# Layer 0 of a four-layer image kernel: half batches in place of batches, and sums of two score tiles added by a DMA before the column sum

### Which function is being tuned?

```python
q = (xf @ Wq.T).reshape(B, L, H, KD).transpose(0, 2, 1, 3)
k = (xf @ Wk.T * SCALING).reshape(B, L, H, KD).transpose(0, 2, 1, 3)
vr = (xf @ Wv.T).reshape(B, L, H, HD).transpose(0, 2, 1, 3)
qr = theta_shift(q, sin_q, cos_q)
kr = theta_shift(k, sin_k[None, None], cos_k[None, None])
qk = jnp.einsum('bhqd,bhkd->bhqk', qr, kr) * mask[None]
den = jnp.clip(jax.lax.stop_gradient(jnp.abs(qk)).sum(-1, keepdims=True), 1.0, 50000.0)
qk = qk / den
out = jnp.einsum('bhqk,bhkd->bhqd', qk, vr).transpose(0, 2, 1, 3)
mu = out.mean(-1, keepdims=True)
var = out.var(-1, keepdims=True)
out = (out - mu) / jnp.sqrt(var + LN_EPS) * ln_g + ln_b
out = jax.nn.gelu(out.reshape(B, L, H * HD), approximate=False)
out = out @ Wo.T
```

### What does the change do?

- **Half batches.** The loop goes over 16 half images (four heads each, 16 quads). The q, k and v of the next half, the variance of the half before and the output projection are no longer at the head of an image; `layer0_fill` puts them one by one behind the scores of set quads, ahead of the weighing.
- **Pair sums.** GpSimd issues an accumulating DMA, SBUF to SBUF, that adds the sizes of an odd quad to those of the even one, 1 MB a pair. The matrix of ones then runs once a pair, on the sum, three pairs late. `sizes` has five slots in place of two, `probs` two in place of three.
- **Signals.** Fills signal their first bank, and VectorE works on that bank while the second is filled.
- **Tables.** The rotation tables shrink to one of 126 columns, read with overlapping rows; the query's scale is split into a part in the decay table and a part by row, which GpSimd multiplies on. The decay table is loaded behind the first image, and only the first quad of each half waits for its part.
- The norm is written over `xT`, and x is read once more for the residual.

Lines taken away are left out below.

```diff
+    turn = np.tile(angle, P // HD)[:, None] * np.arange(2 * SIDE - 1, dtype=f)[None, :]
+    c["rot_table"] = np.concatenate([np.cos(turn), np.sin(turn) * sign], 1).astype(f)
     decay = np.log(1.0 - 2.0 ** (-2.0 - 5.0 * np.arange(NH) / NH))
...
+    by_col = HD ** -0.5 / np.sqrt(line)
+    c["decay"] = (np.exp(d[:, None] * decay[None, :, None, None]) * by_col[None, :, None, :]).reshape(P, NH * MASKW).astype(f)
+    by_row = np.repeat(1.0 / np.sqrt(line), HD, 0).reshape(HALVES, P, SIDE)
+    c["row_scale"] = by_row.transpose(1, 0, 2).reshape(P, HALVES * SIDE).astype(f)
...
+QUADS = 2 * NT
+HALF_BATCHES = HALVES * B
+
+
+def layer0_fill(H, n):
+
+
+    b, g = H // HALVES, H % HALVES
+    if n == 9 and g == 0 and b + 1 < B:
+        return [("gn", b + 1)]
+    if n == (1 if g else 13) and b > 0:
+        return [("out", b - 1, g)]
+    late = 2 * g
+    names = {1 + late: [("q", H + 1)], 3 + late: [("k", H + 1)], 5 + late: [("var", H - 1)], 7 + late: [("v", H + 1)]}.get(n, [])
+    return [name for name in names if 0 <= name[1] < HALF_BATCHES]
...
         O = L.sb("O", [P, HALVES, T])
         D = L.sb("D", [P, HALVES, T])
...
+            (norm.group_mean[:, :], A["group_mean"]), (head_mean[:, :], A["head_mean"]),
+            (table[:, :], A["rot_table"]), (row_scale[:, :, :].rearrange("p g r -> p (g r)"), A["row_scale"]),
             (ln_g[:, :], A["L0_ln_g"]), (ln_b[:, :], A["L0_ln_b"]),
...
+        def turned(k, a):
+
+            t = table[:, k * (2 * SIDE - 1) + a * SIDE // 2:(k + 1) * (2 * SIDE - 1)]
+            return bass.AP(t.tensor, t.offset, [t.ap[0], [1, SIDE // 2], [1, SIDE]])
+
+        HALVED = ("q", "k", "var", "out")
...
+        def slot(N):
+
+            return N // 2 % 3 if N % 2 == 0 else 3 + N // 2 % 2
+
+        def pair_added(eng, p):
+            eng.wait_ge(added[p % 3], 16 * (p // 3 + 1))
+
...
+                def load(b):
+                    sp.dma_start(norm.x(b)[:, :, :], x[b, :, :, :]).then_inc(norm.loaded[b % 2], 16)
+
+                load(0)
+                for g in range(HALVES):
+                    sp.dma_start(decay[:, 4 * g:4 * g + 4, :].rearrange("p h n -> p (h n)"),
+                                 A["decay"][:, 4 * g * MASKW:4 * (g + 1) * MASKW]).then_inc(decay_loaded[g], 16)
+                load(1)
+                for b in range(B + 1):
+                    if b > 0 and b + 1 < B:
+                        ring.is_full(sp, ("v", 2 * b - 1))
+                        load(b + 1)
...
+                def fill(name):
+                    kind, H = name[0], name[1]
+                    if kind == "gn":
+                        norm.average(nc, pe, ring, H)
+                        return
+                    b, g = H // HALVES, H % HALVES
                     out = ring.region(name)
+                    if kind in ("q", "k"):
+                        pe.wait_ge(xn_ready, HALVES * (b + 1))
+                        ring.may_fill(pe, name)
+                        for n in range(2):
+                            i = project(nc, out[:, n * BANK:(n + 1) * BANK], wq if kind == "q" else wk, xT[b % 2], g, n * BANK, (n + 1) * BANK)
+                            if n == 0:
+                                i.then_inc(half_filled, 1)
+                    elif kind == "v":
+                        ring.may_fill(pe, name)
+                        for t in range(NT):
+                            i = project_tokens(nc, out[:, t * P:(t + 1) * P], xT[b % 2], wv[:, :, g * P:(g + 1) * P], t)
+                    elif kind == "var":
+                        pe.wait_ge(squared, H + 1)
...
+                def add_sizes(p):
+                    pair_added(pe, p)
+                    if p % PAIRS == 0 and p > 0:
+                        pe.wait_ge(d_copied, p // PAIRS)
                     for a in range(4):
...
+                def half_full(name, a):
+                    if a == 0:
+                        dve.wait_ge(half_filled, halved_before[name] + 1)
+                    else:
+                        ring.is_full(dve, name)
+
+                def rotate(name):
+                    H = name[1]
+                    U = 2 * H + (name[0] == "k")
                     if U >= 2:
                         dve.wait_ge(rot_done, U - 1)
...
+                def weight(H, n):
+                    N, g, m, J = quad(H, n)
                     s0 = (NT - 1 - J) * ROWS * SIDE + m * BANK
+                    if N >= 2:
+                        dve.wait_ge(weighed, N - 1)
...
+                norm.collect(nc, dve, ring, 0)
+                rotate(("q", 0))
+                rotate(("k", 0))
+                for H in range(HALF_BATCHES):
+                    b, g = H // HALVES, H % HALVES
                     for n in range(QUADS):
+                        weight(H, n)
+                        for name in layer0_fill(H, n):
+                            if name[0] in ("q", "k"):
+                                rotate(name)
+                            elif name[0] == "var":
+                                variance(H - 1)
+                            elif name[0] == "gn":
+                                norm.collect(nc, dve, ring, b + 1)
+                            elif name[0] == "out":
+                                residual(*name[1:])
+                        if g == 0 and b + 1 < B and n == 6:
+                            norm.moments(nc, dve, vstep, b + 1)
...
+                def size(H, n):
+                    N, g, m, J = quad(H, n)
+                    p = N // 2
+                    if N % 2 == 0 and p >= 3:
+                        act.wait_ge(summed, p - 2)
+                    if N % 2 == 1 and p >= 2:
+                        pair_added(act, p - 2)
+                    for q in range(2):
+                        ring.is_taken(act, ("s", N, q))
+                    nc.scalar.activation(sizes[:, slot(N), :, :], probs[:, N % 2, :, :], ACT.Abs).then_inc(sized, 1)
+
...
+                        if n == 0 and H > 0:
+                            copy_output(2 * H - 1)
+                        if n == NT:
+                            copy_output(2 * H)
+                        if n == 5 and H > 0:
+                            copy_sums(2 * H - 1)
+                        if n == 13:
+                            copy_sums(2 * H)
+                        size(H, n)
+                        if n == 0 and H > 0:
+                            squares(H - 1)
+                        if n == 6 + 2 * g and H > 0:
+                            inverse(H - 1)
+                        if n == 7 + 2 * g and H + 1 < HALF_BATCHES:
+                            values(H + 1)
+                        if n == 8 + 2 * g and H > 0:
+                            gelu(H - 1)
+                        if g == 0 and n == 10 and b + 1 < B:
+                            nc.scalar.preload_act_table_set(LN_SET)
+                            norm.root(nc, act, b + 1)
+                copy_output(2 * HALF_BATCHES - 1)
+                squares(HALF_BATCHES - 1)
+                copy_sums(2 * HALF_BATCHES - 1)
+                inverse(HALF_BATCHES - 1)
...
+                def rotate(name):
+                    H = name[1]
+                    U, g = 2 * H + (name[0] == "k"), H % HALVES
+                    for a in range(2):
+                        pool.wait_ge(sw_ready, 2 * U + a + 1)
+                        s = slice(a * BANK, (a + 1) * BANK)
+                        i = nc.gpsimd.tensor_tensor(by_row(sw[:, U % 2, s]), by_row(sw[:, U % 2, s]), turned(1, a), ALU.mult)
+                    pstep(pool, i)
+                    ring.is_taken(pool, name)
+                    to = qk[:, g, U % 2, :]
+                    i = nc.gpsimd.tensor_tensor(to, to, sw[:, U % 2, :], ALU.add)
+                    if name[0] == "q":
+                        pstep(pool, i)
+                        i = nc.gpsimd.tensor_tensor(by_row(to), by_row(to), row_scale[:, g, :].unsqueeze(2).to_broadcast([P, SIDE, SIDE]),
+                                                    ALU.mult)
+                    i.then_inc(rot_done, 1)
+
+                def denominator(k):
+                    g, s = halved(k)
+                    pool.wait_ge(d_copied, k + 1)
+                    pstep(pool, nc.gpsimd.tensor_scalar(D[:, g, s], D[:, g, s], 50000.0, 1.0, ALU.min, ALU.max))
+                    nc.gpsimd.tensor_tensor(D[:, g, s], D[:, g, s], D[:, g, s], ALU.mult).then_inc(den_ready, 1)
+
+                def add_pair(p):
+                    pool.wait_ge(sized, 2 * p + 2)
+                    nc.gpsimd.dma_start(sizes[:, slot(2 * p), :, :], sizes[:, slot(2 * p + 1), :, :],
+                                        accum_op=ALU.add).then_inc(added[p % 3], 16)
+
+                apply(0)
+                rotate(("q", 0))
+                rotate(("k", 0))
+                for H in range(HALF_BATCHES):
+                    b, g = H // HALVES, H % HALVES
+                    for n in range(QUADS):
+                        if n == 5 and H > 0:
 ```

(138 more changed lines are left out.)

326 lines of the change are left out of this document (87 added, 239 removed).

### Where does the old version spend its time?

How to read it: one execution, slowest core, us unless ns; L and a number is a source line. 1 busy time by engine, 2 the same in 40 slices (tenths; PEclk the granted TensorE clock), 3 DMA queues, 4 the chain that set the end, 5 groups by cost and what they waited for, 6 DMA issues and landing times. The chain is left out here.

```text
span 3687.5 us, 95231 instructions
## 1 busy us (share of the span) xinstructions
PE 3198.3 (87%) x39424; PEld 1786.9 (48%) x39424; DVE 2167.8 (59%) x4947; ACT 2017.3 (55%) x4339; POOL 1228.3 (33%) x1462
## 2 busy tenths in 40 slices
PE   4999999999993899999999849999955788877787
PEld 2233323323322566565655527777743555555554
DVE  3776776776772576676766525454543555555454
ACT  1655665665562655556455316666534665555564
POOL 2112212202200222222222112222225767776674
PEclk9999999999996899999999979999977999999998
DMA  3000000000002233323323124445432223222322
GB/s 155 1 24 24 1 24 24 1 24 24 6 7 81 70 86 87 87 67 81 84 72 80 50 100 130 156 149 162 129 123 73 81 91 99 79 90 89 100 84 83
DMA packets 265789, 274.45 MB, mean 74 GB/s; under 512 B 23424, under 2 KB 240272, under 8 KB 260496
## 3 DMA queue, kind: packets, MB, share of 16 engines
q1 hardware_dynamic: 260944, 259.50, 23.5%
q10 hardware_dynamic: 4416, 8.86, 0.6%
HBM read 213.96 MB, written 53.81 MB: 73 GB/s over the span
## 5 line engine op out<-in xcount | busy, mean ns | idle before, releaser
L720 DVE TENSOR_TENSOR l_probs<-l_psum,l_decay 128x1024 f32<-128x1024 f32 x512 | 601.6, 1219 | 173.5 <-PE l_psum L602 173.4
L771 ACT ACTIVATE l_sizes<-l_probs 128x2048 f32<-128x2048 f32 x256 | 488.3, 1910 | 279.7 <-DVE l_probs L720 276.9
L1758 ACT ACTIVATE l_logits<-l_logits,l_low 128x100 f32<-128x100 f32 x1024 | 373.6, 368 | 302.8 <-DVE l_low L1738 301.8
L1765 POOL TENSOR_TENSOR l_logits<-l_logits,l_inv 128x400 f32<-128x400 f32 x256 | 224.3, 877 | 628.0 <-DVE l_inv L1744 623.6
L602 PE MATMUL l_psum<-l_qk 32*128 32x512 f32 x2048 | 312.3, 640 | 8.9 <-DVE l_probs L720 8.5
L627 PE MATMUL l_psum<-l_sizes,l_ones 128*32 128x512 f32 x2048 | 275.4, 609 | 11.1 <-ACT l_D L775 5.9
L1597 POOL TENSOR_TENSOR l_E<-l_E,l_causal 128x1024 f32<-128x1024 f32 x64 | 152.7, 2387 | 381.3 <-DVE l_x_act L1330 222.6
L617 PE MATMUL l_psum<-l_probs,l_V 128*32 128x512 f32 x2048 | 269.5, 598 | 7.0 <-DVE l_probs L720 6.2
L1700 PE MATMUL l_psum<-l_keys,l_q_blocks 128*64 128x100 f32 x4096 | 239.0, 259 | 6.4 <-issue 4.9
L1750 DVE COPY l_PT<-l_psum 100x512 f32<-100x512 f32 x256 | 174.6, 682 | 118.6 <-PE l_psum L1711 118.2
L303 PE MATMUL l_psum<-l_xT,l_w_up 128*128 128x512 f32 x512 | 231.6, 606 | 12.6 <-DVE l_row_var L1388 8.3
(11 more groups left out here) (258 smaller groups left out, 6123.6 us busy)
## 6 DMA issues: line engine op xcount, KB each, us to landing
l_V_windows<-v_image SPq DMA_DIRECT2D x512, 100.0 KB
l_V_windows<-v_padded SPq DMA_DIRECT2D x512, 100.0 KB
l_E<-rows_c SPq DMA_DIRECT2D x64, 512.0 KB, 5.8
l_xT<-y SPq DMA_DIRECT2D x24, 1024.0 KB, 5.3
y<-l_xT SPq DMA_DIRECT2D x32, 512.0 KB, 3.4
l_e_everywhere<-rows_e SPq DMA_DIRECT2D x112, 128.0 KB, 5.7
l_xT<-x SPq DMA_DIRECT2D x8, 1024.0 KB, 5.0
l_res<-y SPq DMA_DIRECT2D x16, 512.0 KB, 6.7
```

Source lines behind the costliest of these rows:

```text
L720: nc.vector.tensor_tensor(probs[:, N % 3, 2 * p:2 * p + 2, :], ring.region(name).rearrange("p (a n) -> p a n", a=2), decay[:, h:h + 2, s0: ...
L771: nc.scalar.activation(sizes[:, N % 2, :, :], probs[:, N % 3, :, :], ACT.Abs).then_inc(sized, 1)
L1758: nc.scalar.activation(e, e, ACT.Exp, scale=-1.0, bias=self.low[:, N % 4, i:i + 1], accum_out=self.total[:, N % 4, i:i + 1]).then_inc(self ...
L1765: nc.gpsimd.tensor_tensor(p, p, self.inv[:, N % 4, :].unsqueeze(2).to_broadcast([P, STEP, NKEY]), ALU.mult).then_inc(self.p_ready, 1)
```

### How long did it take before?

| what | value |
|---|---|
| median of three runs | 3686.93 us |
| profiled execution | 3689.32 us, span 3687.5 us |
| whole span, busy | PE 3198.3 us, DVE 2167.8, ACT 2017.3, POOL 1228.3 |
| 214 to 368 us, busy of 154.00 | PE 150.29, DVE 110.37, ACT 91.01, POOL 29.39; clock 0.99; DMA share 0.07 |
| 830 to 984 us, busy of 154.00 | PE 149.50, DVE 108.07, ACT 91.65, POOL 37.46; clock 1.00; DMA share 0.04 |
| `L771` ACT, sizes of a quad | x256, 488.3 us in all, 1910 ns each |
| load of 1,024 KB of x | 5.0 us from issue to landing |
| last GpSimd instruction of layer 0 | begins at 1101.47 us |

### Faster or slower?

The edit saved 2.7% of the run time.

The changed kernel takes 3589.53 us, the median of four runs (3575.95 to 3601.30), beside 3688.27 us for the kernel before in its four (3686.16 to 3693.68). The ratio is 0.9725, with a 95% interval of 0.9697 to 0.9753: 99 us faster. 3547 us was forecast, within 3480 to 3640.

The account below looks back on a forecast made before the run. TensorE was taken to bound layer 0; gains of 113, 40, 25 and 7 us made an ideal 185 us, less 45 us for risks a gain of 140, so 3547 us, range 3480 to 3640.

Parts of the forecast that it names:

- Half of the column sums: Layer 0, TensorE: halving the sums, which take 0.88 us a quad, was to save 128 x 0.88 = 113 us.
- TensorE's idle time at the head of an image: Layer 0: quads were to fill TensorE's waits, some 5 us an image, saving about 40 us over eight images.
- The start: Initial loads: the 33.4 us wait was to fall to 8 us with the decay table behind the first image, saving 25.
- The tail: End of layer 0: a shorter tail was to give perhaps 7 us.
- The deduction of 45 us: Taken off the ideal 185 us for little slack, the pair sum's landing and GpSimd rotations delaying later issues.
- the landing of the pair sum: Layer 0: the 1 MB sum must land within about 8 us; a plain 1 MB load takes 5.0 us.
- GpSimd's queue: Layer 0: rotations on GpSimd, in front of later issues, were to delay some; part of the 45 us taken off.
- thin slack: Layer 0: quads averaging 2.49 us against VectorE's 2.35 leave slots and two `probs` buffers hardly any slack; within the 45 us.
- the road to a slower kernel: Layer 0: pair sums needing some 14 us would pace pairs at about 8 us, ending near 3760 us; slower had chance 0.14.

### Why was the prediction right in direction and range, and 43 us too low?

**Main cause.** The kernel is faster because TensorE, the limit of layer 0, does half of the column sums: with the sum of two quads' sizes by DMA taken out again, and the rest of the change kept, the kernel took 3664.35 us in place of 3588.45, and an image 130.3 us in place of 118.8. The rest is the earlier start: TensorE's first projection moved from 48.93 to 23.28 us. With the decay table put back in front of the first image, layer 1 began 17.8 us later. The other 8 of the 25.6 us are left for the smaller rotation tables, which no run put back. The two parts, 76 and 25.6 us, cover the 99 us; the rearrangement in half images by itself brought nothing that the times resolve.

**Half of the column sums, 113 us forecast.** The work did fall by 0.88 us a pair; the time fell by 76 us. What is missing is in two places. (1) The pair sum's DMA: with it left out, and the odd quads' sizes missing from the denominator, layer 1 began 14.7 us earlier, and TensorE's waits of 3.24 and 4.70 us for the last sums are part of that. (2) TensorE has less slack towards VectorE and ScalarE. An image lost 16 x 0.88 = 14.1 us of column sums but became only 130.3 - 118.8 = 11.5 us shorter: 8 x 2.6 = 21 us. In an image of the changed kernel eight of the 32 scores take 1.61 to 2.26 us in place of 1.14, 5.5 us in all; where every quad had its column sum, one of 1.43 us and one gap of 1.10 us stand in their place. Together (1) and (2) are 36 us of the 37.

**TensorE's idle time at the head of an image, 40 us forecast.** This step failed. It took the 39.4 us that an image needs beside its 32 quads, and put 5 of them down to waiting, without looking at the head itself. There TensorE went through eight fills (projections and variances) from 306.01 to 330.29 us with no gap. Waits of about the forecast size there were, 3.6 us of gaps in an image, but behind the head and in mid image. With half images and no pair sums they fell to 1.1 us, while the fills, which then stand apart, took 33.5 us in place of 31.9. So an image took 2.9 us less, and layer 1 began 1141.00 - 1109.11 = 31.9 us earlier, of which 25.6 are the start: 6 us are left for all eight images and the tail. At the start of the changed kernel's first half image TensorE waits 4.22 us for GpSimd's rotation, which the full head used to cover: its first scores came without a gap.

**The start, 25 us forecast: 25.6 measured.** The first instruction behind the loads comes at 7.86 us in place of 33.43.

**The tail, 7 us gained by the forecast: 7.5 us lost.** TensorE waits 3.24 and 4.70 us for the last two pair sums, behind the last weighing, and nothing covers them. With the DMAs left out the tail took 41.3 us in place of 42.9 before, so even then it gave 1.6 and not 7. (9.1 of the 14.7 us above are in this tail.)

**The deduction of 45 us.** It stood for thin slack, the landing of the pair sum and GpSimd's queue. About 36 us is what the runs show for these, so the size was near, and part of that is luck: the list puts thin slack and the DMA side by side without a price for each. The 40 us of the heads and the 7 of the tail, taken as gains, are chiefly what put the forecast 43 us too low. The landing was the right worry but harmless in mid image: 7.5 us against a lead of about 8, and with the DMAs left out an image kept its 118.8 us. So the road to a slower kernel, 14 us a sum, was far off.

The Trainium skill, "DMA: Bandwidth & Descriptors", section "Anatomy of one DMA — SWDGE (gpsimd) path", gives about 2.0 us plus the bytes at 436 GB/s for a DMA issued by GpSimd; an estimate from that for 1 MB is 4.4 us, and the accumulating one measured 7.5. The Trainium skill, "Collectives: The Full Stack", section "The bandwidth ceiling", says of a reducing ring step between cores that its add reads two sources, and that it gets about half the rate of a copy. Carried over to this DMA, an estimate is 2.0 + 2 x 2.4 = 6.8 us, which is nearer to the 7.5 measured.

**Where the slack is lost.** A quad without column sum is 2.05 us of TensorE's work. Its follower's second half of scores needs the PSUM slot that VectorE frees 1.27 us (to its start) plus 1.2 us (first half) after the scores began, about 2.5 us. The two halves of the scores then no longer run side by side, and 0.19 us of waiting goes with scores that are 0.47 us longer. With the column sum spread evenly over both quads by query columns a steady pair took 5.04 us in place of 5.46, so for steady pairs this reason is shown. VectorE's own length matters little: products cut to 448 of 512 columns, 1086 ns in place of 1218, gave 1.6 us an image. But steady pairs of that kind are few, three in an image at 0.47 us. Some 4 us an image are five longer scores, 1.75 to 2.26 us, that stand where VectorE also has the variance, the normalising or the statistics, or waits for ScalarE's sizes beside GELU and its table load. With the sums split evenly and no DMAs, three scores of 1.53 to 2.01 us were left, but an image still took 118.9 us: the scores gave back 1.7 us, and the sums, in twice as many pieces, took 1.7 more. That VectorE's and ScalarE's other work is the cause of the longer scores is read from the timeline and wasn't tried by taking one away.

**Open.** The changed kernel's executions spread over 25 us, and the kernel before, measured beside it, over 22; both profiles of the changed kernel are of its shortest. In those two, layer 0 ends within 0.15 us of the same time. Behind it every kernel here gives TensorE the same 32,560 matrix instructions, and this stretch took 2537.8 and 2539.3 us in the changed kernel's two traces, 2546.5 in the kernel before's and up to 2555.9 in the others'. So 18 us of such a spread arise behind layer 0; what makes them isn't shown, and whether layer 0 adds to it isn't either. No run has the pair sums in the old loop over whole images, so whether they would bring their 76 us there isn't shown.

### What carries over to other kernels?

Count idle time of the limiting engine from its own timeline in the stretch, not from a period less the work one knows: a head without overlap looks wasteful, but here the limit was busy through it, and spreading it out gave at most 6 us. Work taken off the limit by a DMA pays where the lead covers the landing; count the last transfers, which nothing covers, and how much slack the next engine leaves, since 113 us of work came back as 76 of time. Before splitting work, ask what runs side by side: a column sum over half the heads saved nothing (1.84 us with the weighing, in place of 1.86), one over half the query columns took 0.45 us in place of 0.88.

### What did the runs show of the hardware?

- Four products of 32 output columns, on separate quarters of the output partitions, run side by side. Column sums of two heads with the weighing took 1.84 us, of four heads 1.86. The Trainium skill, "TensorE: Matmul & The Clock Gate", section "Part 3: Packing small matmuls", says that tiles in different groups of columns work at the same time; the trace agrees with these numbers.
- The same holds for the scores (32 rows each): eight instructions, 0.64 us each, take 1.14 us together, and 1.61 when the second four start late.
- An accumulating DMA of 1 MB within SBUF costs GpSimd 0.87 us to issue and lands after 7.5 us, with 0.78 of the DMA engines' time busy in mid image, and an image on TensorE took no longer for it (118.8 us with the DMAs and without). Other transfers did slow down: the loads of x, 1 MB each, land after 11.8 us in the median. They took 5.0 us before the change, 6.0 and 6.6 in the two runs with the new order of loads but no pair sums, and 9.1 with the pair sums and the decay table loaded ahead of them.
